# Fewer waits at one product, joins ahead of adds and loads split in two, in a graph attention kernel on eight cores

## The chip, the cores and the metric

The kernel runs on the eight cores of one Trainium2 chip; each core computes one of eight batch elements with the same program. The metric is the device time of the slowest core in microseconds. In the text PE is TensorE, DVE is VectorE, ACT is ScalarE, POOL is GpSimd and SP is SyncE, which here issues DMAs only.

## The reference, cut to what matters

```python
def _L0_gnn_ref(h, adj, Wq, bq, Wk, bk, Wv, bv, Wo, bo):      # 8 heads of 32, 1024 nodes
    q = split_heads(h @ Wq.T + bq)
    k = split_heads(h @ Wk.T + bk)
    v = split_heads(h @ Wv.T + bv)
    scores = jnp.einsum('bhqd,bhkd->bhqk', q, k) * scale
    scores = jnp.where((adj == 0)[None, None, :, :], -jnp.inf, scores)
    attn = jax.nn.softmax(scores, axis=-1)
    out = jnp.einsum('bhqk,bhkd->bhqd', attn, v)
    ...
    return out @ Wo.T + bo

def _L1_gnn_ref(x, adj, W, b):
    Wi, Wj = (W[:, :Din], W[:, Din:])
    mi = jnp.einsum('bkd,od->bko', x, Wi)
    mj = jnp.einsum('bkd,od->bko', x, Wj)
    a = adj.astype(x.dtype)
    deg = a.sum(axis=1)
    return deg[None, :, None] * (mi + b) + jnp.einsum('ij,bjo->bio', a, mj)

x = _layernorm(x + _L0_gnn_ref(x, adj, ...), axis=-1)
x = _layernorm(x + _L1_gnn_ref(x, adj, ...), axis=-1)
```

x is 8 x 1024 x 256 in float32 and adj 1024 x 1024 in integers.

## The kernel before, in words

The queries of a core come in eight tiles of 128 and the heads in two groups of four. One *unit* is one head on one tile of queries: 128 x 1024 scores. There are 64 units; eight of them (four heads on two tiles) are an *octet*, and two octets (both head groups) finish a pair of tiles. Every engine runs its own instruction stream, written out by hand in Python as a loop over a step u; step u scores unit u, and everything else is put at a fixed number of steps behind it. Waits on semaphores keep the streams together.

For a unit, PE computes the scores (L1038), DVE adds the mask and keeps the row's lowest value (L759), ACT takes the exponential with the row's sum (L624), PE turns the result in blocks of 128 x 128 into one of three PSUM banks (L1025), ACT and DVE copy the turned halves to `probsT` (L609, L613, L784), and eight steps later PE multiplies them by the values into `pv` (L1014). A small planner, `placed`, goes through all uses of the three banks in order and gives each the bank that comes free first; each use waits for the copy that ends the use before it. By it, the second half of unit 35's turn takes the bank of the second half of unit 34's.

For units 24 to 55 the last two of eight key tiles are turned by DMA, not by PE: SP issues a DMA transpose from the ring (L380), which yields 16-bit halves; four units later it issues DMAs that bring the halves together in `k_parts1` (L391); POOL then joins them in `probsT` with copies (`join`, L490 in even octets, L493 in odd ones), one call for two units. PE's multiplication waits for the joins of its octet ahead of its last two key tiles.

Queries are held as high and low parts stacked on the partitions. Of the second head group, the high parts lie in `w_sb` and the low ones in `attnT`, until both tiles are needed for what their names say. DMAs copy them to `q_stack`: in the lists of `stack` and `stack_late` POOL copies every low part of the queries and SP every high one. DVE's first attention product (L778, step 17) overwrites `attnT` and therefore waits first, at L774 to L777.

POOL's stream, from step 18 on, does at each step what is due, in the order in which the loop lists it: the edge test of an octet (`know_edges`, L447), the reciprocal columns (`guard_cols`, L454 and L459), the second layer's bias times degree (`scale_bias`, L473, steps 33, 49, 65), the deviation of the first layer norm (`deviation`, L465, steps 35, 51, 67), the bias added to x1 (`bias_x1`, L479, steps 38, 54, 70), the joins (from step 33 to 62, at steps that leave 1 and 2 when divided by four), and at step 58 the loads of the eight tiles of the transposed adjacency (`edges`, L529) into the stacks of the first head group, behind a wait for the last halves. The first four tiles land in `q_stack`, the other four in `k_stack`; PE reads them in its last gathers (L1047).

DVE normalises a pair of x1 (L721, step 36) once POOL's deviation is there, PE turns it (L916, step 37), and `own` (L734, steps 41 and 42) reads x1 with the bias.

Of the kernel before, what the change touches and what calls it, by code (L numbers as in the profile page):

```python
# [21 lines left out]
NT = N // P  # L22
# [10 lines left out]
OCT = 2 * HG  # L33
PAIRS = NT // 2
UNITS = H * NT
# [6 lines left out]
XBAR_FROM, XBAR_END = 24, 56  # L42
PE_TILES, LONG_RING = NT - 2, 5
BEHIND = 4
EDGE_STEP, JOIN_STEPS, VALUES_STEP, EDGES_STEP = 9, (9, 10), 18, 58
BANKS = 3
RECIP_STEP, ATTN_STEP = 14, 17
STEPS = UNITS + PV_STEP + 1
# [91 lines left out]
def gnn_layers(nc, x, xT, adj, adjT, ident_in, wqk, bqk, wvT, bv, woT, bo, wijT, bias, out):  # L140

    with ExitStack() as ctx:
# [188 lines left out]
        def wait_stacked(eng, g, h):  # L331
            if g == 0 and h < SPREAD_HEADS:
                eng.wait_ge(first_k_kept, 2 * h + 2)
                eng.wait_ge(first_q_kept, h + 1)
                return
            eng.wait_ge(sp_stacked[g][h], (2 * STACKS - len(POOL_STACKS)) * 16)
            eng.wait_ge(pool_stacked[g][h], (len(POOL_STACKS)) * 16)

        def wait_late(eng, g, h):
            eng.wait_ge(sp_late[g][h], (STACKS - len(POOL_LATE)) * 16)  # L340
            eng.wait_ge(pool_late[g][h], len(POOL_LATE) * 16)
# [69 lines left out]
        def _(pool):  # L411
# [69 lines left out]
            def join(t):  # L481

                n, at = divmod(t - XBAR_FROM, 4)
                pool.wait_ge(paired_in[n % 2], 64 * (n // 2 + 1))

                pool.wait_ge(pv_made, t - OCT + 2)
                to = crossed_place(t)
                halves = paired[n % 2][:, :, at:at + 2, :, :]
                if t // OCT % 2 == 0:
                    pool.tensor_copy(to.rearrange("p u k (n b) -> p b u (k n)", b=2), halves.rearrange("p b u k n -> p b u (k n)")).then_inc(joined, 1)  # L490
                else:
                    for b in range(2):
                        copy = pool.tensor_copy(to.rearrange("p k u (n b) -> p b u k n", b=2)[:, b], halves[:, b])  # L493
                    copy.then_inc(joined, 1)
# [13 lines left out]
            for u in range(VALUES_STEP, STEPS):  # L508
                for s, work in ((EDGE_STEP, know_edges), (RECIP_STEP, guard_cols)):
                    o, at = divmod(u - s, OCT)  # L510
                    if at == 0 and 2 <= o < OCTETS:
                        work(o)
                for s, work in ((EPS_STEP - 1, scale_bias), (EPS_STEP + 1, deviation), (X1T_STEP + 1, bias_x1)):
                    p, at = divmod(u - s, 2 * OCT)
                    if at == 0 and 0 <= p < PAIRS - 1:
                        work(p)
                for j, s in enumerate(JOIN_STEPS):
                    if XBAR_FROM <= u - s < XBAR_END and (u - s) % 4 == 0:
                        join(u - s + 2 * j)
                if 0 <= u - VALUES_STEP < 4 * G:  # L520
                    order_values(u - VALUES_STEP)
                if u == EDGES_STEP:

                    pool.wait_ge(scored, UNITS - OCT)

                    n = (XBAR_END - XBAR_FROM) // 4 - 1
                    pool.wait_ge(paired_in[n % 2], 64 * (n // 2 + 1))
                    for t in range(NT):
                        pool.dma_start(edges[t], adjT[t * P:(t + 1) * P, :]).then_inc(edges_in[t], 16)  # L529
            for work in (scale_bias, deviation, bias_x1):  # L530
                work(PAIRS - 1)
# [128 lines left out]
        def _(dve):  # L660
# [88 lines left out]
            for u in range(STEPS):  # L749
                e = u - 1  # L750
                if 0 <= e < UNITS:

                    dve.wait_ge(scored, e + 1)
                    if XBAR_FROM <= e - LONG_RING < XBAR_END:

                        dve.wait_ge(*crossed_of(e - LONG_RING))
                    if e % (2 * OCT) < 2:
                        dve.wait_ge(mask_made, query_tile(e) + 1)
                    nc.vector.tensor_tensor_reduce(ring_of(e), scores[:, e % 2, :], mask[:, query_tile(e), :], -SCALE, 3e38,  # L759
                                                   ALU.add, ALU.min, low[:, e:e + 1]).then_inc(lowered, 1)  # L760
                if e == 0:
                    low_part(3)
                    make_mask(1)
                if 1 <= e < 3:
                    low_part(FIRST_PIECES + e - 1)
                if u - 1 in Q_STEPS:
                    late_low_part(Q_STEPS.index(u - 1))
                o, at = divmod(u - ATTN_STEP, OCT)
                if at == 0 and 0 <= o < OCTETS:
                    dve.wait_ge(pv_made, OCT * (o + 1))  # L770
                    dve.wait_ge(recipT_kept, o + 1)
                    if o // 2 >= 2:
                        dve.wait_ge(wo_made, o // 2 - 1)
                    if o == 0:  # L774
                        for h in range(HG):
                            wait_stacked(dve, 1, h)
                            wait_late(dve, 1, h)  # L777
                    nc.vector.tensor_tensor(attnT[:, o // 2 % 2, o % 2, :], pv[:, 0:2 * P], recipT[:, :], ALU.mult).then_inc(attn_made, 1)  # L778
                t = u - LAG
                if 0 <= t < UNITS and t not in ACT_BOTH:  # L780

                    bank, count = place("turn", 2 * t + 1)
                    dve.wait_ge(turned_made[bank], count + 1)
                    nc.vector.tensor_copy(turned_place(t, 1), turned_tiles(bank, t)).then_inc(turned_kept[bank], 1)  # L784
                if u - 2 in DEGREE_STEPS[2:]:
                    make_mask(DEGREE_STEPS.index(u - 2))
                o, at = divmod(u - RECIP_STEP, OCT)
                if at == 0 and 0 <= o < OCTETS:
                    dve.wait_ge(probs_made, OCT * (o + 1))
                    dve.wait_ge(edge_known, o + 1)  # L790
                    if o > 0:
                        dve.wait_ge(cols_made, o)
                    nc.vector.reciprocal(recip[:, :], sums[:, o % 2, :]).then_inc(recip_made, 1)  # L793
                if u - 1 in V_STEPS:
                    keep_v(V_STEPS.index(u - 1))
                for s, work in AFTER:
                    p, at = divmod(u - s, 2 * OCT)
                    if at == 0 and 0 <= p < PAIRS - 1:
                        work(p)
                for j in range(2):  # L800
                    for s, work, pairs in ((STAT_STEPS[j], statistics, PAIRS - 1), (NORM_STEPS[j], normalise, PAIRS - 1),
                                           (LOW_STEPS[j], message_low, PAIRS - 2), (OWN_STEPS[j], own, PAIRS - 2)):
                        p, at = divmod(u - s, 2 * OCT)
                        if at == 0 and 0 <= p < pairs:
                            work(2 * p + j)
# [352 lines left out]
```

## Time and profile before

| what | value |
|---|---|
| time, median of 3 runs | 205.58 us (205.52 to 205.82) |
| profiled execution, its own time | 205.87 us |
| its span, slowest core | 203.8 us |
| spans of cores 0 to 7 | 203.8, 199.5, 201.5, 199.6, 203.6, 199.4, 203.2, 203.8 us |
| busy on core 0 | PE 190.5 us (93%), ACT 145.3 (71%), DVE 140.0 (69%), POOL 84.0 (41%) |

The span runs from a core's first instruction to its last; the profiled time also holds what lies around it. Busy shares are means over stages with different limits, and a busy PE is not a PE at its peak. The page shows core 0.

### The profile page before, as it was taken

The page shows a single profiled execution, that of the slowest core. Times are in us where ns is not written, and L with a number is a line of the kernel's source. Part 1 is how long each engine was busy: PE and PEld are TensorE (multiplying, and loading weights), DVE is VectorE, ACT ScalarE, POOL GpSimd, SP SyncE. Part 2 cuts the span into 40 slices and gives each one's busy share as a digit, 9 for nine tenths or more (in the row PEclk, how much of TensorE's full clock was granted, in tenths as well). Part 3 has the DMA queues.
Part 4 walks back from the last instruction along what each step waited for, and adds up shares of the span by engine and source line. Part 5 has one row for each costly group of instructions (what it writes and reads, how often), then busy time and mean ns, then how long its engine had stood idle before and what let it go on. Part 6 is the DMA issues. An engine that isn't in the chain of part 4 may idle for free.

```text
span 203.8 us, 4256 instructions; the slowest of 8 cores (199.4 to 203.8 us)
## 1 busy us (share of the span) xinstructions
PE 190.5 (93%) x1532; PEld 143.3 (70%) x1532; DVE 140.0 (69%) x291; ACT 145.3 (71%) x279; POOL 84.0 (41%) x139
## 2 busy tenths in 40 slices
PE   8799999999997999999997999999999969999990
PEld 8665997966774776766675776557777747699980
DVE  0046867798969798799894758999776741161584
ACT  2146787898994999979995699889779873201452
POOL 1327273929300089016436406654550992512000
PEclk9999999999999999999999999999999999999999
DMA  5789899988799403557669884657555499000023
GB/s 80 217 123 238 183 189 202 230 234 200 137 209 253 136 0 68 64 116 124 100 126 126 88 156 105 126 107 116 123 98 81 156 329 343 0 0 5 0 95 111
DMA packets 35108, 27.48 MB, mean 135 GB/s; under 512 B 20048, under 2 KB 29648, under 8 KB 34960
## 3 DMA queue, kind: packets, MB, share of 16 engines
q1 hardware_dynamic: 30192, 16.20, 38.1%
q0 software_dynamic: 4032, 10.10, 22.4%
q10 hardware_dynamic: 864, 0.92, 1.8%
q8 instruction: 12, 0.20, 0.5%
q14 instruction: 8, 0.07, 0.1%
HBM read 12.52 MB, written 1.05 MB: 67 GB/s over the span
## 4 chain that ended last, share of the span: by engine, by line
PE 33%; issue 31%; POOL 19%; DVE 7%; DMA 5%; ACT 1%; SPq 1%; POOLq 0%; DVEq 0%
PE bank L1025 6%; POOL probsT L493 5%; PE bank L879 4%; POOL probsT L490 4%; PE scores L1047 4%; PE bank L891 4%; PE bank L926 3%; PE pv L1014 3%; DMA wqk_sb<-wqk_dram 3%; PE scores L1038 3%; PE pv L879 3%; DMA k_parts<-xT_sb 2%; POOL wv_sb L500 2%; POOL deg_bias L473 2%; DVE stats L834 1%
## 5 line engine op out<-in xcount | busy, mean ns | idle before, releaser
L759 DVE CUSTOM_DVE_ANT_0 ring<-scores,mask 128x1024 f32<-128x1024 f32 x56 | 67.6, 1212 | 3.0 <-PE scores L1038 2.7
L624 ACT ACTIVATE ring<-ring,low 128x1024 f32<-128x1024 f32 x56 | 64.3, 1148 | 5.5 <-DVE low L759 5.4
L1025 PE MATMUL bank<-ident,ring 128*128 128x128 f32 x396 | 62.7, 277 | 1.9 <-DVE probsT L784 1.0
L1025 PEld LDWEIGHTS bank<-ident,ring 128*128 128x128 f32 x396 | 46.4, 140 | 20.9 <-issue 11.2
L1038 PE MATMUL scores<-k_stack,q_stack 128*128 128x512 f32 x128 | 59.3, 476 | 0.5 <-DVE low L759 0.5
L609 ACT ACTIVATE probsT<-bank 128x512 f32<-128x512 f32 (+1 forms) x64 | 34.5, 539 | 11.7 <-PE bank L1025 10.1
L784 DVE COPY probsT<-bank 128x512 f32<-128x512 f32 (+1 forms) x42 | 26.2, 624 | 9.7 <-PE bank L1025 9.4
L1014 PE MATMUL pv<-probsT,v_rows 128*32 128x256 f32 x448 | 29.8, 385 | 0.1
L1038 PEld LDWEIGHTS scores<-k_stack,q_stack 128*128 128x128 f32 x128 | 23.7, 190 | 2.0 <-DVE low L759 1.5
L1014 PEld LDWEIGHTS pv<-probsT,v_rows 128*32 128x32 f32 x448 | 12.0, 109 | 12.0 <-issue 6.6
L493 POOL COPY probsT<-k_parts 128x512 uint16<-128x512 uint16 x16 | 11.4, 773 | 12.5 <-DMA k_parts<-xT_sb 12.5
L490 POOL COPY probsT<-k_parts 128x1024 uint16<-128x1024 uint16 x8 | 10.7, 1361 | 14.1 <-DMA k_parts<-xT_sb 14.1
L926 PE MATMUL bank<-w_sb,x1T 128*128 128x256 f32 x64 | 15.5, 382 | 0.0
L926 PEld LDWEIGHTS bank<-w_sb,x1T 128*128 128x128 f32 x64 | 11.8, 190 | 2.0 <-issue 0.4
L613 ACT ACTIVATE probsT<-bank 128x384 f32<-128x384 f32 (+1 forms) x22 | 11.9, 539 | 1.4 <-PE bank L1025 1.0
L454 POOL TENSOR_TENSOR guard<-sums,recip 128x8 f32<-128x8 f32 x8 | 1.7, 208 | 26.7 <-DVE recip L793 26.7
L578 ACT ACTIVATE parts<-bank 128x256 fp32r<-128x256 f32 x8 | 3.1, 383 | 11.8 <-PE bank L926 11.8
L879 PE MATMUL bank<-xT_sb,wqk_sb 128*128 128x256 f32 (+1 forms) x32 | 10.0, 445 | 1.2 <-DMA wqk_sb<-wqk_dram 1.2
L778 DVE TENSOR_TENSOR attnT<-pv,recipT 128x256 f32<-128x256 f32 x8 | 3.4, 422 | 10.9 <-PE pv L1014 9.0
L624 ACT ACTIVATION_READ_ACCUMULATOR ring<-ring,low 128x1 f32 x56 | 10.8, 193 | 0.0
L728 DVE TENSOR_TENSOR parts<-bank,parts 128x256 fp32r<-128x256 f32 x8 | 3.4, 422 | 10.3 <-ACT parts L578 10.3
L759 DVE CUSTOM_DVE_ANT_0 wqk_sb<-scores,mask 128x1024 f32<-128x1024 f32 x8 | 9.7, 1207 | 0.1
(107 smaller groups left out, 276.2 us busy)
## 6 DMA issues: line engine op xcount, KB each, us to landing
k_parts<-xT_sb SPq DMA_DIRECT2D x32, 128.0 KB, 3.2
q_stack<-adjT_dram POOLq DMA_DIRECT2D x4, 512.0 KB, 7.0
k_stack<-adjT_dram POOLq DMA_DIRECT2D x4, 512.0 KB, 10.5
mask<-adj_dram POOLq DMA_DIRECT2D x6, 256.0 KB, 8.4
k_stack<-k_parts SPq DMA_DIRECT2D x8, 128.0 KB, 3.9
k_stack<-k_parts POOLq DMA_DIRECT2D x8, 128.0 KB, 3.5
rows<-x_dram SPq DMA_DIRECT2D x1, 1024.0 KB, 11.7
xT_sb<-xT_dram SPq DMA_DIRECT2D x3, 256.0 KB, 6.9
```

The source lines that it names most:

```text
L490: pool.tensor_copy(to.rearrange("p u k (n b) -> p b u (k n)", b=2), halves.rearrange("p b u k n -> p b u (k n)")).then_inc(joined, 1)
L493: copy = pool.tensor_copy(to.rearrange("p k u (n b) -> p b u k n", b=2)[:, b], halves[:, b])
L609: nc.scalar.activation(turned_place(t, 0), turned_tiles(bank, t), ACT.Copy).then_inc(turned_kept[bank], 1)
L613: nc.scalar.activation(turned_place(t, 1), turned_tiles(bank, t), ACT.Copy).then_inc(turned_kept[bank], 1)
L624: act.activation(ring_of(e), ring_of(e), ACT.Exp, bias=low[:, e:e + 1], scale=-1.0, accum_out=sums[:, e // OCT % 2, e % OCT:e % OCT + 1]). ...
L759: nc.vector.tensor_tensor_reduce(ring_of(e), scores[:, e % 2, :], mask[:, query_tile(e), :], -SCALE, 3e38, ALU.add, ALU.min, low[:, e:e + ...
L784: nc.vector.tensor_copy(turned_place(t, 1), turned_tiles(bank, t)).then_inc(turned_kept[bank], 1)
L879: mm = nc.tensor.matmul(bank[:, 0:end - first].rearrange("p (i n) -> p i n", n=QUARTER), wqk_sb[:, g, "kq".index(kind), c, :], xT_sb[:, qu ...
L926: mm = nc.tensor.matmul(mlp_banks[t][:, cols], x1T[:, t // 2 % 2, c, t % 2 * P:(t % 2 + 1) * P], w_sb[:, c, cols], start=(c == 0), stop=(c ...
L1014: mm = nc.tensor.matmul(pv[h * DH:(h + 1) * DH, 0:2 * P], values(o, k)[:, h * DH:(h + 1) * DH], turned_of(o, h, k), start=(k == 0), stop=( ...
L1025: mm = nc.tensor.transpose(banks[bank][:, c * P:(c + 1) * P], ring_of(t)[:, k * P:(k + 1) * P], ident[:, :])
L1038: mm = nc.tensor.matmul(scores[:, u % 2, j * HALF:(j + 1) * HALF], q_stack[g][:, h, q * P:(q + 1) * P], k_stack[g][:, h, j * HALF:(j + 1) ...
```

## The change

Three edits. DVE's first attention product waits for POOL's copies alone, not for SP's. In POOL's stream the joins of a step are issued ahead of `scale_bias`, `deviation` and `bias_x1` of the same step; they meet at steps 33 and 49 (`scale_bias`) and 38 and 54 (`bias_x1`). And four of the eight edge loads stay at step 58, while the other four move to step 62, behind the last join.

```diff
-EDGE_STEP, JOIN_STEPS, VALUES_STEP, EDGES_STEP = 9, (9, 10), 18, 58
+EDGE_STEP, JOIN_STEPS, VALUES_STEP, EDGES_STEPS = 9, (9, 10), 18, (58, 62)
...
+                for j, s in enumerate(JOIN_STEPS):
+                    if XBAR_FROM <= u - s < XBAR_END and (u - s) % 4 == 0:
+                        join(u - s + 2 * j)
                 for s, work in ((EPS_STEP - 1, scale_bias), (EPS_STEP + 1, deviation), (X1T_STEP + 1, bias_x1)):
                     p, at = divmod(u - s, 2 * OCT)
                     if at == 0 and 0 <= p < PAIRS - 1:
                         work(p)
-                for j, s in enumerate(JOIN_STEPS):
-                    if XBAR_FROM <= u - s < XBAR_END and (u - s) % 4 == 0:
-                        join(u - s + 2 * j)
...
-                if u == EDGES_STEP:
-
-                    pool.wait_ge(scored, UNITS - OCT)
-
-                    n = (XBAR_END - XBAR_FROM) // 4 - 1
-                    pool.wait_ge(paired_in[n % 2], 64 * (n // 2 + 1))
-                    for t in range(NT):
+                if u in EDGES_STEPS:
+                    if u == EDGES_STEPS[0]:
+
+                        pool.wait_ge(scored, UNITS - OCT)
+
+                        n = (XBAR_END - XBAR_FROM) // 4 - 1
+                        pool.wait_ge(paired_in[n % 2], 64 * (n // 2 + 1))
+                    for t in range(4) if u == EDGES_STEPS[0] else range(4, NT):
                         pool.dma_start(edges[t], adjT[t * P:(t + 1) * P, :]).then_inc(edges_in[t], 16)
...
                     if o == 0:
+
                         for h in range(HG):
-                            wait_stacked(dve, 1, h)
-                            wait_late(dve, 1, h)
+                            dve.wait_ge(pool_stacked[1][h], len(POOL_STACKS) * 16)
+                            dve.wait_ge(pool_late[1][h], len(POOL_LATE) * 16)
```

## Rows read from the trace of the kernel before

**Rows 1.** The cores: span and mean granted TensorE clock of each.

```profile
core 0: 203.8 us, clock 0.998
core 1: 199.5 us, clock 0.995
```

**Rows 2.** Waits, core 0: waiter <- awaited: total us, times, longest us.

```profile
DVE attnT L778 <- DMA q_stack<-w_sb: 1.9, 1, 1.9
...
PE pv L1014 <- POOL probsT L493: 1.3, 1, 1.3
...
PE bank L934 <- POOL recip_cols L459: 0.8, 1, 0.8
PE pv L1014 <- POOL probsT L490: 0.8, 1, 0.8
```

**Rows 3.** Timeline, DVE's first product, core 0, then 1: start, us, what, [idle before].

```profile
61.05 0.42 DVE L778 TENSOR_TENSOR attnT<-pv,recipT 128x256 f32<-128x256 f32 x1 [1.92 <-DMA q_stack<-w_sb]
...
58.51 0.42 DVE L778 TENSOR_TENSOR attnT<-pv,recipT 128x256 f32<-128x256 f32 x1
```

**Rows 4.** Timeline, POOL: first three of core 0, last two of core 1.

```profile
45.43 3.91 POOL L329 DMA_DIRECT2D q_stack<-attnT  x8 [3.65 <-DVE attnT L678]
...
57.48 0.24 POOL L447 TENSOR_SCALAR sums<-low 128x8 f32<-128x8 f32 x1 [2.27 <-DVE low L759]
...
92.32 0.23 POOL L447 TENSOR_SCALAR sums<-low 128x8 f32<-128x8 f32 x1 [1.99 <-DVE low L759]
...
56.94 0.24 POOL L447 TENSOR_SCALAR sums<-low 128x8 f32<-128x8 f32 x1 [2.26 <-DVE low L759]
...
89.99 0.23 POOL L447 TENSOR_SCALAR sums<-low 128x8 f32<-128x8 f32 x1 [1.99 <-DVE low L759]
```

**Rows 5.** The line of the late copies, L329, core 0: issue to landing.

```profile
DMA to landing us min/median/max: 2.1/3.9/8.9
```

**Rows 6.** Timeline, POOL on core 0, around steps 33 and 38.

```profile
92.53 1.83 POOL L473 TENSOR_SCALAR deg_bias<-bias_sb,deg 128x256 f32<-128x256 f32 x2
95.47 2.82 POOL L493 COPY probsT<-k_parts 128x512 uint16<-128x512 uint16 x4 [1.10 <-DMA k_parts<-xT_sb]
...
107.33 1.28 POOL L479 TENSOR_TENSOR rows<-rows,deg_bias 128x512 f32<-128x512 f32 x1
108.56 1.42 POOL L493 COPY probsT<-k_parts 128x512 uint16<-128x512 uint16 x2
```

**Rows 7.** Timeline, DVE and PE on core 0, around step 36.

```profile
100.08 0.73 DVE L721 TENSOR_SCALAR rows<-rows,moments,rstd 128x256 f32<-128x256 f32 x2
...
101.87 0.55 DVE L784 COPY probsT<-bank 128x384 f32<-128x384 f32 x1
...
102.70 0.49 PE L1025 MATMUL bank<-ident,ring 128*128 128x128 f32 x3
```

**Rows 8.** Timeline, POOL and DVE on core 0, around step 49.

```profile
131.55 2.83 POOL L493 COPY probsT<-k_parts 128x512 uint16<-128x512 uint16 x4
...
136.82 0.72 DVE L721 TENSOR_SCALAR rows<-rows,moments,rstd 128x256 f32<-128x256 f32 x2
```

**Rows 9.** Timeline, POOL and PE on core 0, from step 58 on.

```profile
158.01 2.26 POOL L529 DMA_DIRECT2D q_stack<-adjT_dram  x4 [5.68 <-DMA k_parts<-xT_sb]
...
162.38 1.37 POOL L490 COPY probsT<-k_parts 128x1024 uint16<-128x1024 uint16 x1
...
167.82 0.72 POOL L465 TENSOR_TENSOR rstd<-var_eps,neg_half 128x2 f32<-128x2 f32 x1
...
172.37 0.66 PE L916 MATMUL bank<-ident,rows 128*128 128x128 f32 x4
...
189.14 2.08 PE L1047 MATMUL scores<-parts,k_stack 128*128 128x256 f32 x16
```

**Rows 10.** The line of the edge loads, L529, core 0: issue to landing.

```profile
DMA to landing us min/median/max: 5.9/9.0/11.6
```

**Rows 11.** Windows, core 7, 163 to 168 us; granted clock third from the end.

```profile
163.00:168.00 5.00, 4.38 (x33) 3.12 (x33) 1.40 (x5) 2.08 (x6) 3.34 (x6) 0.66 1.09 299
```

## The prediction

> **What bounds the kernel now.** I read the cores first [rows 1]: the profiled execution took 205.87 us, core 0 spans 203.8 of it (core 7 as much, by the table above), core 1 only 199.5. All run one program, so some 4 us on the slow cores are waits that a fast core does not have. TensorE (PE) is busy for 93% of core 0's span by the same table; what moves PE's idle time moves the end, as the closing adds and sums start behind PE's last gather. Then the waits of core 0 [rows 2]: PE stands 1.3 us for a POOL join (L493), 0.8 for POOL's reciprocal columns and 0.8 for another join (L490); DVE stands 1.9 us at its first attention product for a DMA that reads w_sb. These four are what the change touches. The timelines then give the queue in front of each.
>
> **DVE's first product.** It writes attnT, which until then holds the low parts of the late queries. By `stack_parts` and the lists of who copies what, every copy out of attnT is POOL's (the row of its late ones is [rows 4]) and SP's copies read w_sb. So the eight waits on SP's semaphores, dropped here, guarded nothing that DVE overwrites, and the 1.92 us on core 0 [rows 3] is for one of them. What is late next? POOL issued its copies from 45.43 for 3.91 us [rows 4], so until 49.34; the longest landing among all these copies, SP's too, was 8.9 us [rows 5], so POOL's had landed by 58.2 at the latest, before the product could start (61.05 - 1.92 = 59.13). No other wait takes the place; core 1 started its product with no wait named [rows 3].
> What the 1.92 us cost the program I take from two cores. From POOL's second edge test to its fourth, 16 units apart, core 0 needs 92.32 - 57.48 = 34.84 us and core 1, without the wait, 89.99 - 56.94 = 33.05 [rows 4]. The difference is 1.79 us; the bounds are nothing (the wait absorbed further on) and 1.92. I take 1.79, as both ends of that stretch are paced by the score pipeline.
>
> **The join ahead of x1's bias.** At step 38 POOL runs x1's bias (107.33, 1.28 us) and then the join (108.56, 1.42 us, so until 109.98) on which PE stood 1.3 us [rows 2, 6]. Exchanged, the join starts at 107.33 and ends 108.56 - 107.33 = 1.23 us earlier; that is less than the wait, so 1.23 is the gain, with 0.0 to 0.1 of the wait left. The bias itself ends 1.42 us later; `own` reads it three steps on, and a step lasts 34.84 / 16 = 2.2 us [rows 4], so it has cover. At step 54 the same exchange meets no wait of PE in the list [rows 2] and gives nothing.
>
> **The price of the same move.** The joins also pass `scale_bias` at steps 33 and 49, and that is not free. Before, at step 33, POOL computed the scaled bias at 92.53 (1.83 us for two) while the turned halves were still on their way; the joins began at 95.47, when these landed, and the two took 2.82 us [rows 6]. Now POOL sits in the join's wait until 95.47, joins once, scales, joins again, and only then computes the deviation, 0.72 us (its row is [rows 9]). It ends at 95.47 + 2.82 + 1.83 + 0.72 = 100.84. DVE's normalise, started at 100.08 [rows 7], needs it: DVE waits 0.8 us where it waited for nothing. DVE's copy of 101.87 then ends at 101.87 + 0.55 + 0.8 = 103.22; by the planner's placing, that copy frees the bank of the turn that PE began at 102.70 [rows 7]. PE loses 103.22 - 102.70 = 0.5 us. Bounds: nothing, if PE's order finds slack that I do not see, and the whole 0.8. At step 49 the joins began at 131.55 with no wait named [rows 8], right behind the scaling, so the halves had landed somewhere between 129.72 (131.55 - 1.83) and 131.55. Exchanged, the deviation ends 2.83 + 1.83 + 0.72 = 5.38 us after that, at 135.1 to 136.93, against the normalise at 136.82 [rows 8]: a wait of 0 to 0.1 on core 0. I take 0.1 as a loss of PE; on a core where the halves land later it can be the 0.8 of the first place, which is the upper bound here.
>
> **Edges four and four.** POOL issued the eight edge loads from 158.01, the last join but one began at 162.38 [rows 9], so an issue costs 4.37 / 8 = 0.55 us. With four moved behind the joins, the two joins and the reciprocal columns between them come 162.38 - 158.01 - 2.2 = 2.2 us earlier. PE's two waits behind them are 0.8 + 0.8 = 1.6 us in all [rows 2] (the second follows the first on PE, so the columns must come 0.8 earlier and the join 1.6): both go, with 0.6 us to spare. Gain 1.6; bounds nothing and 2.2, the issue time that is moved.
> What the four push: the edge test, the last but one scaled bias and the deviation behind it, which ended at 167.82 + 0.72 = 168.54 [rows 9]. All work of POOL in that stretch stays the same in sum, so it ends there still, while PE is 1.6 earlier. The normalise after it (two of 0.37) ends at about 169.3, and PE turns x1 at 172.37 [rows 9], then 170.8: 1.5 us of cover remain. The four late loads are issued by about 166; with the longest landing of the eight, 11.6 us [rows 10], they are there at 177.6. PE reads them first at 189.14 [rows 9], some 185 afterwards. SP has no issue left there but the outputs.
>
> **Sum** against the profiled execution: -1.79 - 1.23 - 1.6 + 0.5 + 0.1 = -4.0 us, so 205.87 - 4.0 = 201.9. What lies around the span (205.87 - 203.8 = 2.07) stays. The profiled run is 0.29 above the median of the runs (205.58), against which the same sum gives 201.6. I predict 201.7. Other cores set no higher floor: core 1, which has few of these waits, ends at 199.5, or 201.6 with what lies around it, and it would still gain a little.
>
> **Rivals.**
> 1. *A clock fall stays.* Core 7 has no wait at the first product worth the name, and yet 203.8. In 163 to 168 us its granted clock was 0.66 [rows 11], part of that stretch at the lower of the two levels (1.2 GHz), right behind the two waits of PE at the end; 5 us x 0.34 = 1.7 us lost. Core 0 had the same waits and no fall, so it is not certain on a given core. The Trainium skill, "TensorE: Matmul & The Clock Gate", Part 1, says that the gate follows how busy PE has been; by that rule the fall would go with the waits and this rival lose its place; the row agrees as far as the fall stands behind them. If one core falls all the same: 201.9 + 1.7 = 203.6. Chance 0.09.
> 2. *The landing of the halves does not move.* If transposes and joining DMAs are paced by their queue and not by the work before them, the last joins can start only at the same 160.3 (158.01 + 4 x 0.55) and everything before the edges is given back as a wait there. Then only the 2.2 us of the issues are gained: 205.87 - 2.2 = 203.7. For it: the joins at 95.47 did not begin until the landing, though POOL was free from 94.36 [rows 6]. Against it: they wait for the exponentials, which come earlier with PE, and core 1 passed the fourth edge test 2.33 us ahead of core 0 [rows 4] and ended 4.3 ahead [rows 1]. Chance 0.06.
> 3. *Slower: POOL's second four loads are held.* Behind them stands the deviation that PE's turn of x1 needs. The cover is 1.5 us and the gain 4.0, so from 5.5 us of holding on, the kernel is slower. If they could not be issued until the first four had landed (at most 11.6 us after the last issue [rows 10], so 171.8), the deviation would end about 171.8 + 2.2 + 0.2 + 1.83 + 0.72 = 176.8 and x1 be ready at 177.6 against 170.8: 6.8 us, 205.87 - 4.0 + 6.8 = 208.7. Against it: eight issues in a row took 0.55 each [rows 9]. Chance 0.02. The Trainium skill, "SBUF — State Buffer", Who interferes with whom, says that a DMA issued by GpSimd waits to write its descriptors while a two-port operation of VectorE holds their shared port; DVE's operations of that kind here are the short ones on statistics, so by the rule too the hold would be well below 1 us, and no run here shows one.
> 4. *The change frees nothing on PE*: the waits are absorbed and the 0.8 us stalls of DVE are paid, -0 + 0.8 at most, 205.6 to 206.4. Against it the two-core difference above. Chance 0.03.
>
> **How the numbers follow.** The forecast holds 0.80; its own range goes from all gains with no price, 205.58 - 4.6 = 201.0, to full prices of 0.8 at both places and the first gain at half, 205.87 - 0.9 - 1.23 - 1.6 + 1.6 = 203.7, most of it below 202.8. For 8 in 10 I take 200.9 to 203.6, which takes in the clock case. A difference of about 0.2% (0.4 us) is what can be told from none: faster 0.95 (forecast and rivals 1 and 2), same 0.03 (most of rival 4), slower 0.02.
>
> **What would show it.** Right: DVE's first product without the DMA wait; POOL's copies at steps 38 and 54 ahead of the adds; PE without the three waits; cores 0, 4, 6 and 7 near 200. The price shows as a new wait of DVE's first normalise on POOL's deviation of about 0.8 us. Wrong: a wait on a join of 1 us or more, a clock of 0.5 behind it, or the waits of DVE for POOL grown above 2 us.

## The result, and the profile after

The kernel after takes 203.83 us (median of 8 executions, 202.91 to 204.26). The kernel before, executed beside it, had a median of 206.47 us; the ratio is 0.988, with a 95% interval of 0.985 to 0.991. So the change is faster, by 2.6 us at the medians and not by the forecast 3.9 (205.58 - 201.7), and the time lies 0.2 us above the end of the range. Of the 2.1 us between 201.7 and 203.83 the missing gain is 1.2; the other 0.9 is the kernel before, whose eight executions here have a higher median than the three that the forecast started from. On two of the chips used below most executions of every kernel had cores at a granted clock of 0.86; those times and the spans of cores at such a clock are not used, nor are two executions of the change elsewhere, of 1042 and 212.8 us.

First the cores of the profiled execution (204.16 us), against [rows 1]:

```profile
core 0: 199.9 us, clock 0.991
core 1: 199.8 us, clock 0.997
...
core 3: 202.0 us, clock 0.993
...
core 5: 202.2 us, clock 0.989
core 6: 202.0 us, clock 0.995
```

Core 0 ends where the sum put it: 203.8 - 4.0 = 199.8. But core 0 is no longer the slowest. Core 5 is, 2.3 us behind it, and core 1, which was to gain a little, went from 199.5 to 199.8. Of the cores that were to come near 200, 0 and 7 did (7 with 200.5); 4 and 6 ended at 200.9 and 202.0.

The waits of PE on core 0, answering to [rows 2] (total us, times, longest us), the longest ones:

```profile
PE bank L942 <- DVE warm_up L662: 1.0, 1, 1.0
PE bank L881 <- DMA wqk_sb<-wqk_dram: 0.4, 1, 0.4
PE bank L1027 <- ACT probsT L610: 0.3, 2, 0.2
```

All three waits for POOL are gone, on all eight cores. The timeline of core 0 (start, us, what, [idle before]) shows why, in the order of [rows 3, 4, 6, 7, 9]:

```profile
58.44 0.42 DVE L780 TENSOR_TENSOR attnT<-pv,recipT 128x256 f32<-128x256 f32 x1
...
56.87 0.23 POOL L447 TENSOR_SCALAR sums<-low 128x8 f32<-128x8 f32 x1 [2.27 <-DVE low L760]
...
89.92 0.23 POOL L447 TENSOR_SCALAR sums<-low 128x8 f32<-128x8 f32 x1 [1.99 <-DVE low L760]
...
93.00 1.45 POOL L493 COPY probsT<-k_parts 128x512 uint16<-128x512 uint16 x2 [2.85 <-DMA k_parts<-xT_sb]
94.40 1.83 POOL L473 TENSOR_SCALAR deg_bias<-bias_sb,deg 128x256 f32<-128x256 f32 x2
96.19 1.45 POOL L493 COPY probsT<-k_parts 128x512 uint16<-128x512 uint16 x2
97.58 0.93 POOL L465 TENSOR_TENSOR rstd<-var_eps,neg_half 128x2 f32<-128x2 f32 x1
...
98.55 0.74 DVE L722 TENSOR_SCALAR rows<-rows,moments,rstd 128x256 f32<-128x256 f32 x2 [0.62 <-POOL rstd L465]
...
104.69 1.44 POOL L493 COPY probsT<-k_parts 128x512 uint16<-128x512 uint16 x2
106.07 1.28 POOL L479 TENSOR_TENSOR rows<-rows,deg_bias 128x512 f32<-128x512 f32 x1
...
155.30 2.26 POOL L530 DMA_DIRECT2D q_stack<-adjT_dram  x4 [5.26 <-DMA k_parts<-xT_sb]
157.55 1.39 POOL L490 COPY probsT<-k_parts 128x1024 uint16<-128x1024 uint16 x1
...
160.98 2.19 POOL L530 DMA_DIRECT2D k_stack<-adjT_dram  x4
...
165.99 0.74 DVE L722 TENSOR_SCALAR rows<-rows,moments,rstd 128x256 f32<-128x256 f32 x2 [2.06 <-POOL rstd L465]
...
167.85 0.66 PE L918 MATMUL bank<-ident,rows 128*128 128x128 f32 x4
```

DVE's first product starts with no wait. From the second edge test to the fourth 33.05 us pass, as on core 1 before. The join stands ahead of x1's bias, four edge loads ahead of the last joins and four behind them. The forecast price is there too: the deviation ends behind the second join, and DVE's normalise waits 0.62 us for it. The third normalise waits 2.06 us behind the second four loads, but ends at 166.7, ahead of PE's turn at 167.85: that cover held.

Cut into stages by POOL's edge tests (L447), POOL's last bias and the end of the span (us; the stretches left out, from the first to the second test and from POOL's last bias to PE's end, are 5.8 and 14.5 on every core):

| core | first test | second to fourth | fourth to sixth | sixth to last bias | behind PE's end | span |
|---|---|---|---|---|---|---|
| before, 0 | 51.66 | 34.84 | 37.24 | 54.34 | 5.38 | 203.8 |
| before, 1 | 51.10 | 33.05 | 36.21 | 53.37 | 5.41 | 199.5 |
| after, 0 | 51.04 | 33.05 | 36.60 | 52.86 | 6.00 | 199.9 |
| after, 1 | 51.14 | 33.05 | 36.13 | 52.85 | 6.29 | 199.8 |
| after, 5 | 53.04 | 33.08 | 36.46 | 52.85 | 6.45 | 202.2 |

From the second test to the last bias the eight cores now take 122.0 to 123.3 us, where they took 122.6 to 126.6 before. The two longest are 4 and 6: there DVE's second normalise waits 0.81 and 1.03 us for POOL's deviation, and the stretch behind the sixth test is 0.5 and 0.7 us longer than on core 5. That is where the price at the second place shows. Apart from that the cores differ in the first column, before anything that was changed, and all but core 7 take longer than before in the last column but one, behind everything that was changed. On core 5 the late first test shows in one row of PE's timeline, a wait for a quarter of x:

```profile
11.52 1.99 PE L881 MATMUL bank<-xT_sb,wqk_sb 128*128 128x256 f32 x8 [1.28 <-DMA xT_sb<-xT_dram]
```

Cores 3 and 6 stand 1.39 and 1.41 us at the same place.

### The profile page after: what moved, and what is told of

Read it like the earlier page. It is cut to its first block and busy times, and to the rows that moved or that the text cites. A ratio compares the mean times of both kernels' runs of the same rounds, so it can differ in the third digit from the quotient of the medians.

```text
span 202.2 us, 4252 instructions; the slowest of 8 cores (199.8 to 202.2 us)
## 1 busy us (share of the span) xinstructions
PE 191.8 (95%) x1532; PEld 144.0 (71%) x1532; DVE 139.7 (69%) x291; ACT 145.2 (72%) x279; POOL 84.3 (42%) x139
## 5 line engine op out<-in xcount | busy, mean ns | idle before, releaser
L625 ACT ACTIVATE wqk_sb<-wqk_sb,low 128x1024 f32<-128x1024 f32 x8 | 9.2, 1151 | 0.0
```

The costliest lines, as they stand in the source:

```text
L625: act.activation(ring_of(e), ring_of(e), ACT.Exp, bias=low[:, e:e + 1], scale=-1.0, accum_out=sums[:, e // OCT % 2, e % OCT:e % OCT + 1]). ...
```

## The experiments

Theory 1: the terms of the sum are right for a core; the time is that of the slowest of eight, and it is now set by differences between the cores that the change doesn't touch. Theory 2: the change itself made start and end longer. Theory 3: the price of the joins that pass the scaled bias was put too low. The times of single runs scatter by as much as the effects, so I also use the spans of the single cores of all timed executions:

| kernel | cores | mean span | spread (s.d.) | slowest of eight, median (executions) |
|---|---|---|---|---|
| before | 432 | 202.1 | 1.8 | 204.1 (35) |
| after | 188 | 200.7 | 1.0 | 201.7 (13) |
| after, first part undone | 80 | 201.7 | 1.7 | 203.9 (10) |
| after, third part undone | 80 | 201.4 | 1.5 | 203.45 (10) |
| after, half of two quarters of x | 32 | 200.1 | 0.5 | 201.3 (4) |
| scaled bias first, edges at 62 | 32 | 200.2 | 0.9 | none |
| scaled bias first, edges at 67 | 142 | 200.1 | 0.7 | 200.85 (8) |
| deviation between, edges at 67 | 86 | 200.0 | 0.8 | 200.75 (6) |
| the same, half of two quarters of x | 48 | 199.4 | 0.7 | 200.2 (6) |
| the same, a quarter of the last output | 22 | 199.6 | 0.5 | 200.5 (1) |

The time is the slowest span and some 2.0 us around it (204.16 - 202.2). The rows come from different chips: the mean of before was 201.9 to 202.3 us on four of them, so rows that were not measured on one chip are compared to 0.4 us only.

**The kernels before and after again.** No edit.

> The kernel before, unchanged, beside the kernel after on one chip. Stages are cut by POOL's edge tests (the first some 51 us into the span, then the second, the fourth and the sixth), by PE's last instruction and by the end of the span. Theory 1 (the stages gained what was summed, about 4 us on core 0; the start of the cores, 51.0 to 53.0 us at the first edge test in the profiled run of after against 50.6 to 51.7 before, and the stretch behind PE's last instruction, 6.0 to 6.8 against 5.3 to 6.1, vary from execution to execution): here too a core of the kernel before passes the first edge test at 52 to 53, and some cores take over 6 us behind PE's end. Theory 2 (the change itself made start and tail longer): the first edge test stays between 50.6 and 51.7 and the tail between 5.3 and 5.8 on nearly all cores, as in the first profile of before. The time is 1.000 of the kernel before by both.

> The kernel after, unchanged, a second time. Between the second and the fourth edge test 33.05 us on every core, from the fourth to the sixth 36.1 to 36.7, from the sixth to the last bias of POOL 52.85 to 53.6, as in its first profile. Theory 1: the slowest core is again one with a late first edge test (52 to 53) or a long tail, not one with longer stages in the middle; the ratio to the kernel before is 0.985 to 0.991. Theory 2 (the change made the start late): the same cores 3, 5 and 6 are late again, by 1 to 2 us. Theory 3 (the price of the joins that pass the scaled bias is what is missing): the slowest core is one with over 36.6 between the fourth and the sixth edge test or over 53.3 behind the sixth.

> The kernel before once more, for the start of its cores. So far 14 of its cores passed POOL's first edge test at 50.6 to 51.8 us, 22 cores with the change at 50.3 to 54.7, six of them later than 52. Theory 1 (late first loads are a matter of the execution): among these eight cores at least one passes it later than 52, with PE idle 1 us or more at 10 to 12 us for a load of x. Theory 2 (the change makes the first loads late): all eight lie between 50.6 and 51.8.

> The kernel after, unchanged, as the measure for the runs beside it. By theory 1 (the time is the slowest of eight cores that differ in the landing of their first loads and of the turned halves) the mean over the cores' spans is 200.5 with a spread (standard deviation) of 0.8, the slowest core is 201 to 202.3 and the time 203 to 204.3, ratio to the kernel before 0.985 to 0.991.

> The kernel after, unchanged, beside three runs on its chip. Mean of the spans 200.4 to 200.7, spread 0.8, time 203.0 to 204.3, ratio to the kernel before 0.985 to 0.991.

Before: first test at 51.4 to 51.8 us on six cores, but 6.0 to 6.9 us behind PE's end on all of them. After: the stages as in its first profile (33.04 to 33.07, 36.2 to 36.7, 52.8 to 53.5), core 6 with a first test at 54.74, five others at 50.3 to 51.6. On core 6 PE had stood 1.12 us for weights and 1.47 for x, and its granted clock was 0.50, the lower level, in a window at 11.5 to 14.5 us. Before a second time: core 4 passed the first test at 52.83, PE having stood 1.28 us for weights and 0.79 for x. So both the late start and the long end occur without the change. How often does not come out: later than 52 us were 1 of 22 cores in the profiles of before and 15 of 74 in those of kernels with all or part of the change and the full first loads; this leaves a part of theory 2 open. The late cores change: 3, 5 and 6 in the first profile, 6 in the second, 4 in the last. The third time the change took 202.86, 202.96, 203.39 and 206.03 us: one in the expected 203.0 to 204.3, two just below it, one far above. The last time adds only spans, with a mean of 200.8 us.

**The three parts alone.** Undone was the third part:

```diff
-EDGES_STEPS = (58, 62)
+EDGES_STEPS = (58, 58.5)
-                    for t in range(4) if u == EDGES_STEPS[0] else range(4, NT):
+                    for t in range(NT):
```

> The change without its third part: all eight edge loads again in one go, ahead of the last joins. The step that was summed at 1.6 us is tested: PE's waits for the last joins come back (0.8 and 0.8 us on core 0 of before), the stretch from the sixth edge test to POOL's last bias is 53.5 to 54.5 us in place of 52.85 to 53.6. By the step the mean over the cores' spans rises by 1.0 to 1.6 us from 200.5 (64 cores of the change), the time from 203.8 to about 205. The rival that the gain of this part is given back behind it (PE's turn waits for the late deviation, or the gather for the late edge loads): within 0.4 us of the change.

205.46 us, ratio to before 0.995 (0.990 to 1.000). On core 0 the waits of PE are back:

```profile
PE bank L936 <- POOL recip_cols L459: 1.1, 1, 1.1
...
PE pv L1016 <- POOL probsT L490: 0.8, 1, 0.8
```

and the first part:

```diff
-                            dve.wait_ge(pool_stacked[1][h], len(POOL_STACKS) * 16)
-                            dve.wait_ge(pool_late[1][h], len(POOL_LATE) * 16)
+                            wait_stacked(dve, 1, h)
+                            wait_late(dve, 1, h)
```

> The change without its first part: DVE's first attention product waits for all copies of late queries again. The step that was summed at 1.79 us on core 0: from the second to the fourth edge test the cores need 33.05 (those that the wait misses) to 34.9 us, mean 34.0, in place of 33.05 on every core. Theory 1 (a core's time is the sum of its stages): the mean over the cores' spans is 0.9 to 1.0 us above 200.5, their spread grows, and the slowest, hence the time, rises by 0.9 to 1.8. The rival that the wait is absorbed behind the fourth edge test: the later stages are shorter by as much, and the time stays at 203.8.

205.93 us, ratio 0.9985 (0.995 to 1.002). The stretch from the second to the fourth test takes 33.05 to 36.92 us. Core 2, the longest:

```profile
61.74 0.42 DVE L780 TENSOR_TENSOR attnT<-pv,recipT 128x256 f32<-128x256 f32 x1 [2.55 <-DMA q_stack<-w_sb]
...
57.54 0.24 POOL L447 TENSOR_SCALAR sums<-low 128x8 f32<-128x8 f32 x1 [2.27 <-DVE low L760]
...
94.46 0.23 POOL L447 TENSOR_SCALAR sums<-low 128x8 f32<-128x8 f32 x1 [1.99 <-DVE low L760]
```

Each part is worth its own: undone, the first raises the mean of the cores by 1.1 us and the slowest by 2.2, the third by 0.8 and 1.75, against the change on other chips. Beside before on their own chip, at 0.995 and 0.9985, both also come out behind the change beside before on its own (0.988). Neither is absorbed. The second part was not undone by itself. As 1.1 and 0.8 are already more than the 1.5 us that the mean core gained, nothing is left for it there once its price is paid.

A part of what a wait costs is the clock. On the core 2 above PE stood 1.6 and 0.5 us behind DVE's late product, and from 64.0 to 67.4 us its granted clock was 0.50; so a wait of 2.55 us made the stretch 3.9 us longer than 33.05. With the third part undone core 6 had the same at 165.5 to 168.5 us, behind PE's waits of 1.4 and 0.8. In the profiles with both parts no core had such a fall to 0.50 between its first edge test and PE's end.

**The price of the move.** Scaled bias and deviation are ahead of the joins again, as in the kernel before; only x1's bias stays behind them. The last three of these runs also issue the second four edge loads at step 67:

```diff
+                for s, work in ((EPS_STEP - 1, scale_bias), (EPS_STEP + 1, deviation)):
...
                 for j, s in enumerate(JOIN_STEPS):
...
-                for s, work in ((EPS_STEP - 1, scale_bias), (EPS_STEP + 1, deviation), (X1T_STEP + 1, bias_x1)):
+                p, at = divmod(u - X1T_STEP - 1, 2 * OCT)
+                if at == 0 and 0 <= p < PAIRS - 1:
+                    bias_x1(p)
...
-EDGES_STEPS = (58, 62)
+EDGES_STEPS = (58, 67)
```

> The change, but with the scaled bias and the deviation ahead of the joins as in the kernel before; only x1's bias stays behind them. This takes the price away that was put at 0.5 and 0.1 us. Theory 1: DVE's first normalise waits for POOL no longer (0.62 us in the profile of after), the stretch from the fourth to the sixth edge test falls from 36.1 to 36.7 to about 36.0 on every core, the 0.5 to 0.7 us extra of two cores behind the sixth test goes; the slowest core gains 0.3 to 0.8 us, so 0.996 to 0.998 of after. Theory 3 (the price is what brought the time from 201.7 to 203.8): 1.5 us or more gained, about 0.992 of after. A third outcome, the rival that the cover holds: no difference from after, since DVE's wait is absorbed.

> As the run with the scaled bias first, and the second four edge loads are issued behind the last deviation but one (at step 67 in place of 62), so that the normalise that PE's turn waits on is not held behind their issue (2.06 us of DVE's wait in the profile of after, ended 1.1 us ahead of PE's turn). If that cover holds, as the profile of after says, the time is that of the run with the scaled bias first within 0.2%, and DVE's third wait for the deviation shrinks from 2.06 to below 0.5 us. If the late deviation costs PE something on the slower cores, 0.3 to 0.5 us less. If the edge loads land too late for PE's gathers, PE waits at the gather and the time grows by 1 us or more.

> The scaled bias and the deviation ahead of the joins in the order of code as before, only x1's bias behind them; the second four edge loads at step 67. Theory 1: the stretch from the fourth to the sixth edge test is 35.9 us on every core (36.1 to 36.7 with the change), so the mean of the spans falls by 0.3 to 0.5 us to 200.1; the slowest core falls by as much or a little less, since late starts stay: 203.0 to 203.6, ratio 0.982 to 0.986. If the price at the two places was no part of the miss, the time is that of the change within 0.2 us.

> Scaled bias first, deviation behind the joins, second four edge loads at step 67, a third time: between the change and the run with the deviation between the joins, 0.3 to 0.8 us faster than the change. If what counts is only whether the deviation sits behind joins that wait, it is as slow as the change on cores whose halves land late, and the difference shrinks to 0.2 us.

From the fourth to the sixth test 35.9 us pass on the six cores of the first run and the two of the second, where the change has 36.1 to 36.7: the price at the first place is 0.2 to 0.8 us. The first run still has the edge loads at step 62, so this is the move alone. DVE's normalise there waits no longer (first row on core 0 of the third run):

```profile
97.96 0.73 DVE L725 TENSOR_SCALAR rows<-rows,moments,rstd 128x256 f32<-128x256 f32 x2
```

The deviation is still behind joins, two steps later, and where halves land late it is still held: on core 0 of the first run PE stood 0.8 us for x1, and 1.6 for joins. Late halves also hold PE directly: two cores of the third run had 36.8 and 37.0 us between the tests, and there PE stood 0.8 and 0.7 us for a join, not for x1; POOL had waited 7 us for the halves. The third run took 202.83 us (202.38 to 204.55), beside 202.86, 202.96, 203.39 and 206.03 of the change on its chip: no difference that these few can tell. The cores tell more. On each of the three chips that ran both, their mean lies below the change's: 200.2 and 200.3 us (first and second run) against 200.9, 199.95 against 200.4, 200.1 against 200.8. The edge loads at 67 add nothing that shows. The second run has two times, 202.70 and 203.53 us, the other two add spans alone.

**The deviation between the joins.**

```diff
-                for s, work in ((EPS_STEP - 1, scale_bias), (EPS_STEP + 1, deviation)):
+                for s, work in ((EPS_STEP - 1, scale_bias), (EPS_STEP, deviation)):
```

> As the run with the scaled bias first, and the deviation one step earlier, so between the two joins and not behind them. What it tells apart: in six runs single cores had PE standing 0.8 to 2.3 us at some 136 us for DVE's normalise, which waited for the deviation behind joins whose halves landed late. With the deviation ahead of the second join that wait goes, and the spread between the cores with it: no core over 53.3 us behind the sixth edge test, mean of the spans 200.0, spread 0.6, time 202.7 to 203.3. The rival: the second join, now held until the variance is there (at some 130.3), is late for PE in its turn, and a wait of PE for a join of 0.5 us or more takes its place.

> Scaled bias first, deviation between the two joins, second four edge loads behind it, a second time. By the core spans so far (mean 199.84 against 200.5 of the change) 0.5 to 1.0 us faster than the change beside it: 202.5 to 203.0, ratio to the kernel before 0.981 to 0.985. The rival: its gain of the first time was the chip's, and it lies within 0.3 us of the change.

202.75 us (201.59 to 204.24), ratio to before 0.985 (0.980 to 0.991); the second run adds only spans. In no core of the two profiles does a normalise hold PE now (0.2 us on one core of the last run below, which has the same order). A wait of PE for a join, which the rival named, came on core 0, and the stretch behind the sixth test was 54.4 us there:

```profile
142.77 0.42 PE L1019 MATMUL pv<-probsT,wv_sb 128*32 128x256 f32 x4 [0.87 <-POOL probsT L493]
```

But it is not the join that the deviation now holds. It is one four steps on, behind a join for whose halves POOL had waited 5.85 us, until 139.07. So the rival's way is not shown, and the late landing is once more what costs. The mean of the cores is 200.0 us, that with the scaled bias first 200.1: no better that these runs can tell.

**The start.** Of two quarters of x half the channels are not loaded but set to zero:

```diff
-            load(xT_sb[:, 3, :, :], xT[:, 3, :, :], xT_in[3])
+            load(xT_sb[:, 3, 0:1, :], xT[:, 3, 0:1, :], xT_in[3])
...
+            for i in (2, 3):
+                pool.memset(xT_sb[:, i, 1:2, :], 0.0).then_inc(rest_made, 1)
```

> The change, but of the third and fourth quarter of x at the start only half the channels are loaded (128 KB each in place of 256), the other half is set to zero by POOL while it waits for the identity; all later work is the same in amount. Theory 1 (the slowest of eight cores is now one whose first loads of x were late; they share the memory with the other cores): these quarters land earlier, no core stands 1 us or more for them at 10 to 12 us, the first edge test lies within 1 us on all cores (50.3 to 51.5 in place of 51.0 to 53.0), and the slowest core, hence the time, falls by 0.7 to 1.5 us, 0.993 to 0.996 of the change, though the fastest core gains next to nothing. The rival (the late start is not for the amount of the first loads, or the tail sets the slowest core): the first edge test spreads as before and the time is that of the change within 0.4 us.

203.31 us (202.07 to 203.65). The start did what was expected: the first test at 50.6 to 51.4 us on all cores, no PE wait for x over 0.7, and the spread of the spans fell from 0.8 (the first 64 cores of the change) to 0.5. The time was only 0.5 us below the 203.83 of the change, and on another chip. In the profiled execution one core stood at the second place of the price, and made it the slowest by 1.1 us. The timeline of core 1:

```profile
130.38 1.46 POOL L496 COPY probsT<-k_parts 128x512 uint16<-128x512 uint16 x2 [5.15 <-DMA k_parts<-xT_sb]
131.78 1.84 POOL L476 TENSOR_SCALAR deg_bias<-bias_sb,deg 128x256 f32<-128x256 f32 x2
133.56 1.43 POOL L496 COPY probsT<-k_parts 128x512 uint16<-128x512 uint16 x2
134.93 0.72 POOL L468 TENSOR_TENSOR rstd<-var_eps,neg_half 128x2 f32<-128x2 f32 x1
...
135.68 0.73 DVE L725 TENSOR_SCALAR rows<-rows,moments,rstd 128x256 f32<-128x256 f32 x2 [3.15 <-POOL rstd L468]
...
136.56 0.63 PE L921 MATMUL bank<-ident,rows 128*128 128x128 f32 x4 [2.32 <-DVE rows L725]
```

The halves landed late, POOL sat in the join, and scaling, second join and deviation came behind it one after the other; DVE waited 3.15 us and PE 2.32. The same place cost PE 0.9 and 1.5 us on one core each of the runs with the third and the first part undone.

**Both causes out.**

> As the run with the deviation between the joins, and as in the run with half of the first x: of the third and fourth quarter of x at the start half the channels are not loaded but set to zero. Both causes of theory 1 are taken out, late starts and the price of the move. If they are the whole of the miss, all eight cores end within 1 us of one another, mean 199.7 to 200.0, slowest 200.3 to 200.8, and the time is 202.3 to 202.9; what is then left above the predicted 201.7 is the longer stretch behind PE's end (6.0 to 6.8 us against 5.3 to 5.8 on most cores in the first profile of before). If something else spreads the cores, the slowest stays at 201.5 or more.

202.21 us (201.87 to 203.56), ratio to before 0.983 (0.979 to 0.987). The cores:

```profile
core 0: 199.9 us, clock 0.994
core 1: 199.0 us, clock 0.989
core 2: 199.1 us, clock 0.989
core 3: 200.0 us, clock 0.992
core 4: 199.0 us, clock 0.993
core 5: 199.2 us, clock 0.994
core 6: 199.7 us, clock 0.994
core 7: 199.6 us, clock 0.992
```

All eight lie within 1.0 us, and the slowest has 6.5 us behind PE's end. On this chip the change took 203.2 us (median of four), so the two together are worth some 1.0 us of the time, and 0.95 of the cores' mean (199.4 against 200.4). Some 0.6 of it is a price that the sum had counted. So these two do not fill the miss: at 202.21 the kernel is 0.5 us above the 201.7, without a price that the 201.7 holds. What is left has the size of the longer stretch behind PE's end, 6.5 against 5.4 us.

**The end.**

```diff
-                sp.dma_start(out[:, first:end, :], rows[:, first:end, :]).then_inc(out_sent, 16)
+                cols = D if end < NT else D // 4
+                sp.dma_start(out[:, first:end, 0:cols], rows[:, first:end, 0:cols]).then_inc(out_sent, 16)
```

> As the run with the deviation between the joins, but of the last tile of the output only a quarter of the columns is written (32 KB in place of 128). If the stretch behind PE's end is long for the amount that eight cores write at one time, the last landing falls from 2.7 to 3.4 us to 2.1 or less, the stretch from 6.0 to 6.8 us to 5.3 or less on every core, and the time by 0.6 to 1.0 us. If the landing has a time of its own that the amount doesn't set, both stay within 0.2 us.

The time is 202.43 us, of a single execution. The stretch behind PE's end is 5.6 to 5.8 us on every core, where the same kernel with the whole output has 5.9 to 6.8. The spread is gone, but the 5.3 of the expectation is not reached: 32 KB still take 2.3 to 2.5 us to land. So the amount sets most of the excess in this one execution, and not the whole stretch.

What sets the excess from core to core came out of the profiles side by side. The last two output writes of a core (KB each, median us to landing), first of before, core 0, then of the change, core 5:

```profile
out_dram<-rows SPq DMA_DIRECT2D x2, 128.0 KB, 2.2
```

```profile
out_dram<-rows SPq DMA_DIRECT2D x2, 128.0 KB, 3.2
```

The cores are to be read in pairs, 0 and 1, 2 and 3 and so on. In sixteen profiles, all but that with a quarter of the last output and the third of the change, 40 pairs end PE's work within 1.5 us of one another, each counted from its own core's start; the stretch behind it is 5.6 to 6.9 us there, mean 6.30. In the 12 pairs further apart it is 5.3 to 5.8, mean 5.43. The bound of 1.5 us was chosen with the numbers in view (no pair lies between 1.4 and 1.7). Several profiles have both kinds, as that with the first part undone: cores 0 and 1, 3.7 us apart, land such a write in 2.2 us; cores 4 and 5, 1.1 us apart, in 2.8 and 3.2. Its last wait of SP (us, times, longest), for cores 0, 1, 4 and 5:

```profile
SPq L142 <- DMA out_dram<-rows: 1.7, 1, 1.7
...
SPq L142 <- DMA out_dram<-rows: 1.8, 1, 1.8
...
SPq L142 <- DMA out_dram<-rows: 2.5, 1, 2.5
...
SPq L142 <- DMA out_dram<-rows: 2.7, 1, 2.7
```

Before, cores 0 and 1 ended 4.3 us apart, and 6 of the 11 pairs in its three profiles more than 1.5 us; in three profiles of the change it is 2 of 9. By this reading the change, which makes the cores alike, makes the pairs end together, and so gives back 0.6 us on core 0 and 0.9 on core 1. The Trainium skill, "HBM Reference", Specifications (TRN2), says that the two cores of a pair share the bandwidth of one memory stack; the pairs above agree as to which cores meet. That it is the memory, and not another thing that a pair shares, no run here shows; nor was a pair moved apart on purpose.

## Why the prediction was right or wrong

*The terms of the sum held on core 0.* The first product gave 34.84 - 33.05 = 1.79 us, as summed. The fourth to sixth test gave 0.64, for 1.23 - 0.5 = 0.73. The last stage gave 1.48, for 1.6 - 0.1. Its start was 0.62 earlier and its end 0.62 longer, which cancel; that the span came out at 199.9 for 199.8 is partly this luck.

*The step that failed: "Other cores set no higher floor".* With it the sum put at nothing, without a reason, any difference at the start and behind PE's end. ("What lies around the span" is another thing, and did stay: 2.0 us for 2.07.) I took the fastest core of one execution, core 1, as what is left when the waits go. It gained 0.6 us in the stages, as I wrote, and lost 0.9 behind PE's end. Core 5, now the slowest, shows the whole of it. From the second test to the last bias it took 122.4 us, just what the sum leaves core 0 (34.84 + 37.24 + 54.34 - 4.0). But it passed its first test 1.4 us later than core 0 had before (53.04 for 51.66), and took 1.1 us more behind PE's end (6.45 for 5.38). These are the 2.4 us by which it ends above the 199.8 of the sum. Before, the waits hid such scatter, since they made 4 us of difference by themselves. That the late start goes with the amount of x loaded first is what the two runs with half of two quarters point to: none of their 16 cores passed its first test later than 51.4 us, where 15 of 74 were later than 52. Why the end is longer is shown only as far as the pairs and the one run with a quarter of the last output go; the rest stays open. Over all executions, on several chips, the mean core gained 1.5 us and the slowest 2.4, not 4. Core 0 was one of the slowest of its execution, so its waits were more than the mean's.

*A term that was mis-sized: the price at the second place.* I took 0.1 us with 0.8 as the upper bound, from a core whose halves had landed early. Where they land late it was up to 2.32 us on PE. The bound was the price of the first place, where POOL waits 2.85 us in the join on core 0; in the row above it waited 5.15 us, and PE's turn of x1 stands right behind the normalise. The chain was the one that I had worked out; I gave it no late landing. On the mean core it is a small term: without both prices, 0.4 to 0.7 us less on each of three chips, where the sum had 0.6. It counts where a single late core sets the time.

*The bounds of the first term were too narrow.* On core 1 of the last profile of before DVE's product waited 3.55 us, the granted clock had a mean of 0.83 in the 10 us after 60 (0.50 from 63.5 to 66.5), the stretch to the fourth test was 4.35 us above 33.05, and the core took 208.2. The upper bound of 1.92 was one core of one execution.

*The rivals.* 1, the clock fall: gone. On core 7 this window, 3 us earlier as the core's work now is, holds 1.00 (third from the end), against 0.66 in [rows 11], and no other core has one there:

```profile
160.00:165.00 5.00, 4.88 (x47) 3.53 (x46) 2.92 (x8) 4.98 (x11) 4.97 (x9) 1.00 0.60 172
```

The Trainium skill, "TensorE: Matmul & The Clock Gate", Part 1, has the gate follow how busy PE is; by it the fall would go with the waits, and the row agrees. The cores on which a part undone brought waits and fall back say the same. Rival 2's 203.7 is near the time measured, but not its mechanism: on core 0 the wait ahead of the edge loads ended at 155.30, 2.7 us earlier than before, so the landing moved with the work. Rival 3: the second four were issued in 2.19 us, 0.55 each, with no hold. Rival 4: refuted by the two runs with a part undone.

## What to carry to other kernels

A program on eight cores takes as long as its slowest core. Read the terms of a sum on that core, but read the floor from all cores and from more than one execution: how far their starts and ends scatter once the waits are gone, and that is added to the mean and not to the best core. When work is moved behind something that waits for a DMA, price it with the DMA's latest landing on any core, not with that of the core on the page.

## What the runs showed that I had not expected

Two cores of a pair that end within 1.5 us of one another take 0.9 us more behind PE's end for the same work (mean 6.30 us, against 5.43); where the profile has both, the difference is in the landing of the last 128 KB. And 1 MB of x at the start lands up to 2 us later on some cores: core 5's PE stood 1.28 us for it, core 4's not at all. Each of the 15 first tests later than 52 us with the change was on one core of a pair only. With 256 KB less of x none of the 16 cores in two profiles stood over 0.7 us for it, and their first edge tests lay within 0.8 and 1.1 us. And waits of PE that come to some 2 us can cost more than themselves: on single cores, though not on all that waited so long, the granted clock was 0.50 right behind them.
